# Ranks of edges within node groups: a scan on VectorE replaced by counts on TensorE

## The chip, the cores and the metric

The kernel runs on one core of a Trainium2 chip. The metric is the device time of one execution in microseconds (us). Three runs of the kernel before took 1870.42, 1867.80 and 1872.08 us, median 1870.42. The profiled execution took 1870.98 us, of which 1869.6 us lie between its first and its last instruction; the rest, 1.4 us, lies around them.

## The reference, cut to what matters

Two graph attention layers over 3125 nodes with 1024 features and 50,000 edges (`src`, `dst`, sorted by `dst`). Layer 0 starts with a layer norm and one product with a 1024 x 1024 weight:

```python
h = jnp.maximum(_layernorm(x, axis=-1), 0.0)
xp = (h @ W).reshape(N, H, C)               # H = 4 heads of C = 256
a_src = jnp.einsum('nhc,hc->nh', xp, att_src)
a_dst = jnp.einsum('nhc,hc->nh', xp, att_dst)
# layer 0: softmax over the edges of each dst, weighted sum of xp[src]
# layer 1: the same edges, but grouped by src:
rowsum = jax.ops.segment_sum(e, src, num_segments=N)
h_prime = jax.ops.segment_sum(e[:, None] * h[dst], src, num_segments=N)
```

The edges come sorted by `dst`, as layer 0 wants them. Layer 1 sums over `src`, so the kernel needs lists of the edges by `src` too, and it makes them on the chip.

## The kernel before

The kernel has three stages, each a block of instruction streams for the five engines, one behind the other: `lists_and_project` (the first stage, the only one that the change touches), `attend` (layer 0) and `collect` (layer 1).

The first stage does two jobs side by side. The dense job runs over 25 tiles of 128 nodes. For each tile ScalarE takes the statistics of the layer norm (`statistics`, L510 to L516), VectorE turns them into scale and bias (`rescale`, L677 and L679), ScalarE normalises (`normalise`, L523), TensorE transposes the tile in two halves (`transpose_h`, L590), ScalarE copies the halves out of PSUM (`keep_transposed`, L530), TensorE multiplies with the weight in two parts (`multiply`, L600), ScalarE copies the product out (`keep_xp`, L538), VectorE makes the eight attention sums of a row (`score`, L689), GpSimd splits them into three bfloat16 parts, and ScalarE starts the store of the row (`store_row`, L546).

The list job makes the lists by `src`. Nodes fall into 100 groups ("windows") of 32. The 50,176 edge places (50,000 and padding) fall into 28 chunks of 14 x 128. For every edge of a chunk the kernel wants its rank: how many earlier edges of the chunk have a `src` in the same window. With the rank it places the edge into a run of 48 spots per window (`spread_chunk`), adds the runs up on TensorE (`pack_runs`, L624), keeps them (`keep_run`, L828 and L829) and scatters them to memory from GpSimd (`scatter`, L464).

The ranks come from `rank_chunk` on VectorE: a chunk of window numbers is read from memory on all of 100 partitions (`load_chunk`, L385), partition w marks the edges of window w (L781), a scan counts them up (L785, 1792 columns), two small operations keep where each window's run begins (L787, L789), and a product leaves the count at the marked edges alone (L793). `add_ranks` on TensorE (L613) then sums over the windows, which turns the ranks to one edge per partition. `spread_chunk` builds the 0/1 table of edges by window (`of_window`, L810), and from the ranks the spots (L813 to L819).

The order of the work is written out by hand, one instruction stream per engine; a loop over the tiles i is unrolled in each ("step i"). `chunks_of(i)` deals the 28 chunks to 24 steps, so that steps -1, 5, 11 and 17 get two and all others to step 22 one. VectorE ranks the chunks of i in step i, TensorE turns their ranks in step i+1, VectorE spreads and TensorE packs them in step i+2, VectorE keeps their runs in step i+3. An engine takes its instructions strictly in this order, so whatever stands behind one that waits is late too. TensorE's stream of one step is

```python
transpose_h(i + 1, 0); multiply(i, 0)
transpose_h(i + 1, 1); multiply(i, 1)
for c in chunks_of(i - 1): add_ranks(c)
for c in chunks_of(i - 2): pack_runs(c)
```

and VectorE's is `keep_run`s, `spread_chunk`s, `rescale(i + 2)`, `rank_chunk`s, in step 6 the list by `dst` (L725 to L742), in steps 17 to 24 a product for layer 1 (L836), and `score(i)`. The list by `dst` is transposed by TensorE in step 7 (`turn_lists`, L635) and copied by ScalarE (L573, L575), and TensorE goes on only then.

Of the kernel before, what the change touches and what calls it, by code (L numbers as in the profile page):

```python
# [130 lines left out]
def build(nc, x, src, dst, w0, att_src, att_dst, bias, w1, a1, out):  # L131
# [5 lines left out]
    win_d = dram("edge_windows", [1, EPAD], BF16)  # L137
# [6 lines left out]
    with ExitStack() as ctx:  # L144
        ident = ctx.enter_context(nc.sbuf_tensor("ident", [P, P], F32))
        flag = ctx.enter_context(nc.sbuf_tensor("flag", [1, 1], I32))
        with ExitStack() as sparse:
# [11 lines left out]
            with ExitStack() as layer0:  # L159
# [12 lines left out]
                lists_and_project(nc, x, src, dst, w0, att_src, att_dst, w1, a1, pack_d, last_d, win_d, va_d,  # L172
# [9 lines left out]
def lists_and_project(nc, x, src, dst, w0, att_src, att_dst, w1, a1, pack_d, last_d, win_d, va_d, list_d,  # L182
# [3 lines left out]
    AHEAD = 3  # L186
# [3 lines left out]
    ROOT = float(D) ** 0.5  # L190
    with ExitStack() as ctx:
# [31 lines left out]
        win16 = sb("win16", [EQ, LEN], BF16)  # L223
# [3 lines left out]
        chunk = [sb(f"chunk{k}", [NWP, CW], BF16) for k in range(AHEAD)]  # L227
        mine = [sb(f"mine{k}", [NWP, CW], F16) for k in range(2)]
        running = sb("running", [NWP, CW], F16)
        placed = [sb(f"placed{k}", [NWP, CW], F16) for k in range(2)]  # L230
# [17 lines left out]
        ones16 = sb("ones16", [P, 1], F16)  # L248
# [15 lines left out]
        win_T = sb("win_T", [P, BLK], F16)  # L264
        high_T = sb("high_T", [P, BLK], F16)
# [6 lines left out]
        windows_i = sb("windows_i", [P, NWP], I32)  # L272
        spots = sb("spots", [P, SPAN], F16)
        of_window = [sb(f"of_window{k}", [P, CB, NWP], F16) for k in range(2)]
        at_spot = sb("at_spot", [P, CB, SPAN], F16)
        parts = [sb(f"parts{k}", [P, CB, 2, SPAN], F16) for k in range(2)]
# [7 lines left out]
        nought = ctx.enter_context(nc.psum_tensor("nought", [P, HALF], F32))  # L284
# [33 lines left out]
        win_done = sem("win_done")  # L318
        win_out = sem("win_out")
# [14 lines left out]
        chunk_in = [sem(f"chunk_in{k}") for k in range(AHEAD)]  # L334
        chunk_used = sem("chunk_used")
        scanned = sem("scanned")
        placed_done = sem("placed_done")
        ranked = sem("ranked")
        field_math = sem("field_math")
        place_math = sem("place_math")  # L340
        spread_done = sem("spread_done")
# [21 lines left out]
        def packed_at(c):  # L363

            n = c - group(c)[0]
            return aux[1][0:NWP, 2 * n * SPAN:2 * (n + 1) * SPAN]

        @block.sync
        def _(sp):
# [9 lines left out]

            def load_chunk(c):  # L380
                if c == 0:
                    sp.wait_ge(win_out, 16 * EJ)
                if c >= AHEAD:
                    sp.wait_ge(chunk_used, c - AHEAD + 1)
                sp.dma_start(chunk[c % AHEAD][:, :], win_d[0:1, c * CW:(c + 1) * CW].to_broadcast([NWP, CW]))\  # L385
                    .then_inc(chunk_in[c % AHEAD], 16)

# [20 lines left out]
            sp.wait_ge(win_done, 1)  # L408
            for j in range(EJ):
                sp.dma_start(in_blocks(win_d[0, :], j), win16[:, j * P:(j + 1) * P]).then_inc(win_out, 16)  # L410
# [11 lines left out]
            for c in range(AHEAD):  # L422
                load_chunk(c)
            sp.dma_start(a_bc[:, :, :].rearrange("p k n -> p (k n)"), a1.to_broadcast([P, 2 * D])).then_inc(a1_in, 16)
            for i in range(2, TILES):
                load(i)
                for c in chunks_of(i - 3):
                    if c + AHEAD < CHUNKS:
                        load_chunk(c + AHEAD)
# [10 lines left out]
        def _(pool):  # L440
# [15 lines left out]
            pool.iota(windows_i[:, :], pattern=[[1, NWP]], base=0, channel_multiplier=0).then_inc(iota_set, 1)  # L456
# [44 lines left out]
        def _(act):  # L501
# [37 lines left out]

            def store_row(i):  # L540
# [14 lines left out]
            act.activation(win_T[:, :], aux[0][:, 0:BLK], ACT.Copy).then_inc(parts_kept, 1)  # L555
            act.activation(pay_T[:, :], aux[1][:, 0:BLK], ACT.Copy).then_inc(parts_kept, 1)
            statistics(1)
            normalise(1)
            for i in range(TILES):
                if i + 1 < TILES:  # L560
                    keep_transposed(i + 1, 0)
                if i + 2 < TILES:
                    statistics(i + 2)
                if i + 1 < TILES:
                    keep_transposed(i + 1, 1)
                if i + 2 < TILES:
                    normalise(i + 2)
                if i >= 1:
                    store_row(i - 1)
                keep_xp(i)  # L570
                if i == LIST_STEP + 1:
# [4 lines left out]
                        .then_inc(list_kept, 1)  # L576
            act.wait_ge(va_turned, 1)
# [6 lines left out]
        def _(pe):  # L584
# [20 lines left out]
            def add_ranks(c):  # L605
                pe.wait_ge(placed_done, c + 1)
                pe.wait_ge(parts_kept, 3)
                first, _ = group(c)
                if first >= 1:
                    pe.wait_ge(spread_done, first)  # L610
                for i in range(CB):
                    col = (c - first) * CB + i
                    last = pe.matmul(aux[0][:, col:col + 1], placed[c % 2][:, i * P:(i + 1) * P], ones16[0:NWP, :],  # L613
                                     start=True, stop=True)
                last.then_inc(ranked, 1)

            def pack_runs(c):
# [5 lines left out]
                for i in range(CB):  # L623
                    last = pe.matmul(packed_at(c), of_window[c % 2][:, i, :],  # L624
                                     parts[c % 2][:, i, :, :].rearrange("p k n -> p (k n)"),
# [3 lines left out]
            def turn_lists(ranks, runs):  # L629
                pe.wait_ge(list_ready, 3)  # L630
                pe.wait_ge(spread_done, ranks)
# [17 lines left out]
            pe.wait_ge(consts, 1)  # L649
            for i in range(TILES):  # L650
# [9 lines left out]
                for c in chunks_of(i - 1):  # L660
                    add_ranks(c)
# [7 lines left out]
        def _(dve):  # L669
# [30 lines left out]
            def split_edges():  # L700
# [6 lines left out]
                dve.tensor_copy(win16[:, :], part_i[1][:, :]).then_inc(win_done, 1)  # L707
# [53 lines left out]
            def fields():  # L761


                dve.wait_ge(parts_kept, 3)
# [8 lines left out]
                then(dve.tensor_scalar(way0[:, :], field_T[:, :], float(SPAN + 1), -1.0, ALU.mult, ALU.add),  # L773
                     field_math)

            def rank_chunk(c):

                dve.wait_ge(chunk_in[c % AHEAD], 16 * (c // AHEAD + 1))
                if c >= 2:
                    dve.wait_ge(placed_done, c - 1)  # L780
                then(dve.tensor_scalar(mine[c % 2][:, :], chunk[c % AHEAD][:, :], wid[0:NWP, :], None, ALU.is_equal),  # L781
                     chunk_used)
                if c >= 1:
                    dve.wait_ge(placed_done, c)
                then(dve.tensor_tensor_scan(running[:, :], mine[c % 2][:, :], nought[0:NWP, 0:1].to_broadcast([NWP, CW]),  # L785
                                            0.0, ALU.add, ALU.max), scanned)
                then(dve.scalar_tensor_tensor(out=bases[:, c + 1:c + 2], in0=running[:, CW - 1:CW],  # L787
                                              scalar=bases[:, c:c + 1], in1=full[:, :], op0=ALU.add, op1=ALU.min), scanned)
                then(dve.scalar_tensor_tensor(out=starts[:, c:c + 1], in0=bases[:, c:c + 1], scalar=sign[0:NWP, :],  # L789
                                              in1=region0[0:NWP, :], op0=ALU.mult, op1=ALU.add), scanned)  # L790
                if c >= 2:
                    dve.wait_ge(ranked, c - 1)
# [2481 lines left out]
```

## Time and profile before

| | us |
|---|---|
| median of three runs | 1870.42 |
| profiled execution | 1870.98 |
| its span, first to last instruction | 1869.6 |
| TensorE busy | 1513.0 (81%) |
| VectorE busy | 1225.3 (66%) |
| GpSimd busy | 1032.5 (55%) |
| ScalarE busy | 449.8 (24%) |

The page's forty slices of 46.7 us show three stretches. In the first eleven slices (the first stage, to about 512 us) VectorE is at nine tenths, TensorE at seven to nine, ScalarE at two to three, and the DMA engines at two to three behind the loading at the start. From there on the DMA engines are at nine tenths and the others below them, with GpSimd (which issues the gathers) at seven. A busy share says little where an engine's work is pipelined, as TensorE's is; the waits and the order in time say more, and the sections below go by these.

### The profile page before, as it was taken

The numbers are of one execution on the slowest core, as the hardware profiler recorded it, in microseconds if no ns is written. First come the engines' busy times: TensorE is split into PE (matmuls) and PEld (weight loads), VectorE is DVE, ScalarE is ACT, GpSimd is POOL, SyncE is SP. The second block draws the span as 40 slices with busy tenths as digits, with TensorE's granted clock in tenths as the row PEclk, the third lists the DMA queues.
The fourth block names the chain that finished last, engine by engine and source line by source line (L and its number), as shares of the span: only waits on it lengthen the run. The fifth ranks groups of instructions, "written<-read, shape, count | busy, mean of one in ns | idle before, by whom it ended". The sixth has DMA issues, their size and how long they took to land. (4 is left out here: it accounts for less than half of the span.)

```text
span 1869.6 us, 29067 instructions
## 1 busy us (share of the span) xinstructions
PE 1513.0 (81%) x11057; PEld 808.4 (43%) x11057; DVE 1225.3 (66%) x2827; ACT 449.8 (24%) x768; POOL 1032.5 (55%) x1062
## 2 busy tenths in 40 slices
PE   4797999977638777777777787738999999999996
PEld 2353544543314444444444444403554455554554
DVE  3999999998746777777777777734444444444442
ACT  3232332333001212221222122122222222222222
POOL 1121212121277777777777765067777777777760
PEclk9898899989858889898988878968999999999998
DMA  7232332232199999999999999289999999999981
GB/s 245 78 95 71 95 100 77 81 118 76 55 400 399 399 404 387 401 408 391 403 405 396 404 396 352 104 319 408 408 403 398 397 404 403 400 398 408 406 351 58
DMA packets 170583, 556.15 MB, mean 297 GB/s; under 512 B 32161, under 2 KB 37144, under 8 KB 170080
## 3 DMA queue, kind: packets, MB, share of 16 engines
q0 software_dynamic: 128128, 418.07, 57.1%
q1 hardware_dynamic: 38708, 122.21, 18.0%
q10 hardware_dynamic: 3600, 13.93, 2.0%
q8 instruction: 90, 1.47, 0.3%
q14 instruction: 57, 0.47, 0.1%
HBM read 547.51 MB, written 54.98 MB: 322 GB/s over the span
## 5 line engine op out<-in xcount | busy, mean ns | idle before, releaser
L1119 POOL DMA_INDIRECT ring<-layer_rows,idx x360 | 388.8, 1080 | 147.9 <-issue 103.0
L1700 POOL DMA_INDIRECT ring<-layer_rows,idx x368 | 378.7, 1029 | 112.1 <-issue 110.0
L600 PE MATMUL mm<-w_sb,hT 128*128 128x512 f32 x800 | 361.7, 606 | 0.0
L1249 PE MATMUL acc<-ring,weight 128*32 128x256 f32 (+1 forms) x3600 | 300.1, 444 | 4.7 <-DVE weight L1391 4.7
L600 PEld LDWEIGHTS mm<-w_sb,hT 128*128 128x128 f32 x800 | 152.8, 196 | 174.3 <-issue 174.3
L1762 PE MATMUL acc<-ring,weight 128*32 128x512 f32 x1568 | 197.3, 610 | 32.8 <-ACT weight L1710 32.7
L1249 PEld LDWEIGHTS acc<-ring,weight 128*32 128x32 f32 (+1 forms) x3600 | 143.4, 129 | 113.3 <-issue 63.4
L477 POOL CAST row_l<-asd 128x4 bf16<-128x4 f32 x25 | 4.8, 191 | 336.3 <-DVE asd L689 336.3
L1356 DVE TENSOR_REDUCE highest<-wide 128x4 f32<-128x512 f32 x125 | 85.1, 681 | 148.7 <-PE wide L1203 147.9
L1844 DVE TENSOR_TENSOR weight<-neg_al,ring 128x128 f32<-128x128 f32 x100 | 29.1, 291 | 232.5 <-DMA ring<-layer_rows,idx 209.5
L1794 PE MATMUL mm_l<-w_high,hT_high 128*128 128x512 f32 x400 | 165.3, 413 | 1.8 <-DVE y L1876 1.8
L1796 PE MATMUL mm_l<-w_high,hT_low 128*128 128x512 f32 x400 | 158.5, 396 | 0.0
L1795 PE MATMUL mm_l<-w_low,hT_high 128*128 128x512 f32 x400 | 158.3, 396 | 0.0
L1710 ACT ACTIVATE weight<-weight 128x128 f32<-128x128 f32 x125 | 38.7, 310 | 450.2 <-DVE weight L1849 445.7
L1129 ACT ACTIVATE score_T<-turned 128x128 bf16<-128x128 f32 (+1 forms) x125 | 34.3, 274 | 344.5 <-PE turned L1185 327.8
L785 DVE TENSOR_TENSOR_SCAN running<-mine,nought 100x1792 f16<-100x1792 f16 x28 | 108.8, 3887 | 1.0
L1762 PEld LDWEIGHTS acc<-ring,weight 128*32 128x32 f32 x1568 | 43.8, 110 | 129.7 <-issue 129.7
L1794 PEld LDWEIGHTS mm_l<-w_high,hT_high 128*128 128x128 f32 x400 | 75.2, 188 | 56.0 <-issue 38.2
L1185 PE MATMUL turned<-ident,ring 128*12 128x128 bf16 x450 | 30.5, 232 | 76.7 <-DMA ring<-layer_rows,idx 62.9
L689 DVE CUSTOM_DVE_ANT_0 prod<-row_l,att_bc 128x256 f32<-128x256 f32 x200 | 84.8, 424 | 10.0 <-issue 2.5
L1796 PEld LDWEIGHTS mm_l<-w_high,hT_low 128*128 128x128 f32 x400 | 75.3, 188 | 18.2
L1795 PEld LDWEIGHTS mm_l<-w_low,hT_high 128*128 128x128 f32 x400 | 75.6, 189 | 15.1
(282 smaller groups left out, 2318.1 us busy)
## 6 DMA issues: line engine op xcount, KB each, us to landing
layer_rows<-row_l ACTq DMA_DIRECT2D x25, 544.0 KB
layer_rows<-row_l SPq DMA_DIRECT2D x25, 544.0 KB, 6.6
x<-xb SPq DMA_DIRECT2D x25, 512.0 KB
x1t<-x SPq DMA_DIRECT2D x25, 512.0 KB, 8.8
xt<-in_x_dram SPq DMA_DIRECT2D x24, 512.0 KB, 5.8
xb<-in_x_dram SPq DMA_DIRECT2D x24, 512.0 KB, 11.2
own<-layer_rows SPq DMA_DIRECT2D x24, 512.0 KB
out_dram<-y SPq DMA_DIRECT2D x24, 512.0 KB
```

What stands on the lines that cost most here:

```text
L600: last = pe.matmul(mm[k][:, f * HALF:(f + 1) * HALF], hT[k][:, c, :], w_sb[:, c, f * HALF:(f + 1) * HALF], start=c == 0, stop=c == KC - 1)
L689: dve.tensor_tensor_reduce(out=prod[:, :], in0=row[k][:, h * C:(h + 1) * C], in1=att_bc[:, j, h * C:(h + 1) * C], scale=1.0, scalar=0.0, o ...
L785: then(dve.tensor_tensor_scan(running[:, :], mine[c % 2][:, :], nought[0:NWP, 0:1].to_broadcast([NWP, CW]), 0.0, ALU.add, ALU.max), scanned)
L1119: pool.indirect_dma_start(out=ring[:, t % 2, blocks(c), :][:, q, :], out_offset=None, in_=lines_of(table0), in_offset=bass.IndirectOffsetO ...
L1249: last = pe.matmul(acc[t % 2][k * n:(k + 1) * n, h, :], by[:, k, h, :], ring[:, t % 2, blocks(c), h * C:(h + 1) * C][:, k, :], start=c == ...
L1356: then(dve.tensor_reduce(highest[:, c, :], wide[r % 2][:, :, :], AX_X, ALU.max), maxed)
L1700: pool.indirect_dma_start(out=fetched(t, c)[:, q, :], out_offset=None, in_=lines_of(table1), in_offset=bass.IndirectOffsetOnAxis(ap=idx, a ...
L1710: act.activation(weight[t % 2][:, c, :], weight[t % 2][:, c, :], ACT.Exp).then_inc(weighed, 1)
L1762: last = pe.matmul(acc[t % 2][q * wide:(q + 1) * wide, f * HALF:(f + 1) * HALF], weight[t % 2][:, c, q * wide:(q + 1) * wide], fetched(t, ...
L1794: pe.matmul(mm[:, cols], hT_high[:, c, :], w_high[:, c, cols], start=c == 0, stop=False)
L1795: pe.matmul(mm[:, cols], hT_high[:, c, :], w_low[:, c, cols], start=False, stop=False)
L1796: last = pe.matmul(mm[:, cols], hT_low[:, c, :], w_high[:, c, cols], start=False, stop=c == KC - 1)
```

## The change

The ranks are counted another way. The 0/1 table `of_window` (now four buffers of 128 x 14 x 100) is built by ScalarE (`mark_chunk`): for each of the chunk's 14 columns of 128 edges, one activation squares the difference of a line of window numbers and the edge's own, with the edge's number as a bias per partition; one more over all 1400 columns takes relu(1 - square), which is 1 where the difference was 0. TensorE (`count_up`) multiplies the table with a fixed triangular 0/1 matrix `before`, 14 products of 100 columns added up in PSUM: for each partition and window, how many edges of the window lie on lower partitions. ScalarE copies these counts out of PSUM (`keep_counts`). VectorE (`spread_chunk`) multiplies the table with them, adds the halves, compares the 14 window numbers of a partition with each other under a mask of what is earlier, and sums both with one reduction over 64 terms: the rank. `rank_chunk`, `load_chunk`, the window numbers in memory (L410) and the table on VectorE (L810) go. Two more columns of ones in `parts` give the runs' lengths with `pack_runs`, so that the two small operations on where runs begin move to `keep_run`.

```diff
+            def mark_chunk(c):
+                if c >= AHEAD:
+                    act.wait_ge(packed_done, c - AHEAD + 1)
+                for i in range(CB):
+                    act.activation(of_window[c % AHEAD][:, i, :], windows[:, :], ACT.Square,
+                                   bias=neg_win[:, c * CB + i:c * CB + i + 1]).then_inc(squared, 1)
+                act.wait_ge(squared, CB * (c + 1))
+                marks = of_window[c % AHEAD][:, :, :].rearrange("p b w -> p (b w)")
+                act.activation(marks, marks, ACT.Relu, bias=one[:, :], scale=-1.0).then_inc(marked, 1)
+            def keep_counts(c):
+                act.wait_ge(counted_up, end)
+                if c >= AHEAD:
+                    act.wait_ge(spread_done, c - AHEAD + 1)
+                act.activation(counts[c % AHEAD][:, :], counted_at(c), ACT.Copy).then_inc(counts_kept, 1)
...
                 if i + 2 < TILES:
                     statistics(i + 2)
+                for c in chunks_of(i - 1)[:1]:
+                    mark_chunk(c)
                 if i + 1 < TILES:
                     keep_transposed(i + 1, 1)
                 if i + 2 < TILES:
                     normalise(i + 2)
+                for c in chunks_of(i - 1)[1:]:
+                    mark_chunk(c)
                 if i >= 1:
                     store_row(i - 1)
                 keep_xp(i)
...
+                for c in chunks_of(i - 1):
+                    keep_counts(c)
...
-            def add_ranks(c):
-                pe.wait_ge(placed_done, c + 1)
+            def count_up(c):
+                pe.wait_ge(marked, c + 1)
                 first, _ = group(c)
                 if first >= 1:
-                    pe.wait_ge(spread_done, first)
+                    pe.wait_ge(counts_kept, first)
                 for i in range(CB):
-                    last = pe.matmul(aux[0][:, col:col + 1], placed[c % 2][:, i * P:(i + 1) * P], ones16[0:NWP, :],
-                                     start=True, stop=True)
-                last.then_inc(ranked, 1)
+                    last = pe.matmul(counted_at(c), before[:, :], of_window[c % AHEAD][:, i, :], start=i == 0, stop=i == CB - 1)
+                last.then_inc(counted_up, 1)
...
-                then(dve.tensor_tensor(of_window[k][:, :, :], along(win_T[:, cols], NWP), across(windows[:, :], NWP),
-                                       ALU.is_equal), place_math)
-                dve.wait_ge(ranked, end)
+                then(dve.tensor_tensor(terms[:, :, FOLD:FOLD + CB], along(win_T[:, cols], CB),
+                                       across(win_T[:, cols], CB), ALU.is_equal), place_math)
+                dve.wait_ge(counts_kept, c + 1)
+                dve.tensor_tensor(looked[:, :, :], of_window[c % AHEAD][:, :, :], across(counts[c % AHEAD][:, :], NWP),
+                                  ALU.mult).then_inc(looked_up, 1)
+                then(dve.tensor_tensor(terms[:, :, FOLD:FOLD + CB], terms[:, :, FOLD:FOLD + CB], earlier[:, :, :],
+                                       ALU.mult), place_math)
+                then(dve.tensor_tensor(terms[:, :, 0:FOLD], looked[:, :, 0:FOLD], looked[:, :, FOLD:NWP], ALU.add),
+                     place_math)
+                then(dve.tensor_reduce(rank[:, :], terms[:, :, :], axis=AX_X, op=ALU.add), place_math)
...
-                for c in chunks_of(i):
-                    rank_chunk(c)
```

Two places show how the instructions now stand. The first is ScalarE in step 6, one of the steps with two chunks to mark. Before, with `xt` the tile that comes in, `hT` its transposed halves and `row_l` the row that goes out:

```order
L530 ACTIVATE hT<-tp 128x512
L510 ACTIVATE unread,shift_m<-xt 128x1024
L513 ACTIVATE unread,var_l_0<-xt,shift_m 128x1024
L516 ACTIVATE std_l_0<-var_l_0,eps 128x1
L530 ACTIVATE hT<-tp 128x512
L523 ACTIVATE ht<-xt,nbias_l_0,rstd_l_0 128x1024
L546 DMA layer_rows<-row_l_1 128x1088
L538 ACTIVATE row_l_0<-mm 128x1024
```

Now the same step (from the statistics' last instruction on), in the new line numbers; L538 and L542 are `mark_chunk`, L549 is `keep_counts`:

```order
L506 ACTIVATE std_l_0<-var_l_0,eps 128x1
L538 ACTIVATE of_window<-windows,neg_win 128x100 x14
L542 ACTIVATE of_window<-of_window,one 128x1400
L520 ACTIVATE hT<-tp 128x512
L513 ACTIVATE ht<-xt,nbias_l_0,rstd_l_0 128x1024
L538 ACTIVATE of_window<-windows,neg_win 128x100 x14
L542 ACTIVATE of_window<-of_window,one 128x1400
L557 DMA layer_rows<-row_l_1 128x1088
L528 ACTIVATE row_l_0<-mm 128x1024
L549 ACTIVATE counts<-aux 128x100 x2
```

One table stands between the statistics and the copy of the second half; the second one stands between the normalisation and the copy of the product.

The second place is VectorE behind the keeping of a run, in any step with one chunk. Before, the spread of one chunk, the rescaling of a tile, and the rank of another chunk (L793 follows):

```order
L810 TENSOR_TENSOR of_window<-win_T,windows 128x1400
L813 TENSOR_TENSOR place_f<-aux,way 128x14
L814 TENSOR_TENSOR place<-place_f,way 128x14
L815 TENSOR_TENSOR at_spot<-place,spots 128x672
L817 TENSOR_TENSOR parts<-at_spot,high_T 128x14x48
L819 TENSOR_TENSOR parts<-at_spot,low_T 128x14x48
L677 RECIPROCAL rstd_l_1<-std_l_1 128x1
L679 SCALAR_TENSOR_TENSOR nbias_l_1<-shift_m,rstd_l_1 128x1
L781 TENSOR_SCALAR mine<-chunk,wid 100x1792
L785 SCALAR_TENSOR_TENSOR running<-mine,nought 100x1792
L787 SCALAR_TENSOR_TENSOR bases<-running,bases,full 100x1
L789 SCALAR_TENSOR_TENSOR starts<-bases,sign,region 100x1
```

Now the same, with `looked` the table times the counts and `rank_terms` the 64 terms of a rank; the score follows directly:

```order
L799 TENSOR_TENSOR rank_terms<-win_T 128x14x14
L802 TENSOR_TENSOR looked<-of_window,counts 128x1400
L804 TENSOR_TENSOR rank_terms<-rank_terms,earlier 128x14x14
L807 TENSOR_TENSOR rank_terms<-looked 128x14x50
L809 TENSOR_REDUCE rank<-rank_terms 128x14
L810 TENSOR_TENSOR place_f<-rank,way 128x14
L811 TENSOR_TENSOR place<-place_f,way 128x14
L812 TENSOR_TENSOR at_spot<-place,spots 128x672
L816 TENSOR_TENSOR parts<-at_spot,high_T 128x14x48
L818 TENSOR_TENSOR parts<-at_spot,low_T 128x14x48
L692 RECIPROCAL rstd_l_1<-std_l_1 128x1
L694 SCALAR_TENSOR_TENSOR nbias_l_1<-shift_m,rstd_l_1 128x1
```

The rescaling, for which ScalarE's normalisation waits, stands behind a longer spread; the five instructions of the rank behind it are gone.

## Rows read from the trace of the kernel before

**Rows 1.** Busy time in the stretch of steps 1 to 24, with TensorE's granted clock.
```profile
60.00:498.00 438.00, 396.66 (x1701) 201.65 (x1701) 410.27 (x896) 133.73 (x203) 87.36 (x147) 0.94 0.27 85
```
Its columns: stretch, length, then busy time (and instructions) of TensorE, its weight loads, VectorE, ScalarE and GpSimd, granted clock, DMA share, GB/s.

**Rows 2.** TensorE in order of time: start, duration, instruction, idle time before it.
```profile
59.06 1.11 PE L590 MATMUL tp<-ident,ht 128*128 128x128 f32 x4 [1.01 <-ACT ht L523]
...
212.12 0.62 PE L590 MATMUL tp<-ident,ht 128*128 128x128 f32 x4
...
226.76 0.49 PE L613 MATMUL aux<-ones,placed 100*128 100x1 f16 x14
227.11 0.83 PE L624 MATMUL aux<-parts,of_window 128*100 128x96 f16 x14
227.78 0.62 PE L590 MATMUL tp<-ident,ht 128*128 128x128 f32 x4
...
294.70 0.51 PE L613 MATMUL aux<-ones,placed 100*128 100x1 f16 x14 [3.81 <-DVE parts L819]
...
498.02 0.81 PE L624 MATMUL aux<-parts,of_window 128*100 128x96 f16 x14
```

**Rows 3.** For whom TensorE waited in steps 1 to 24: us, times, longest.
```profile
PE aux L613 <- DVE parts L819: 23.3, 8, 5.1
PE aux L635 <- DVE parts L819: 9.0, 1, 9.0
PE tp L590 <- ACT ht L523: 7.4, 3, 6.7
PE aux L613 <- ACT loc L575: 1.6, 1, 1.6
```

**Rows 4.** Short stretches of TensorE alone: length, busy time, granted clock.
```profile
292.00:296.00 4.00, 1.30 (x25) 0.65 0.04 15
...
440.00:444.00 4.00, 3.06 (x36) 1.00 0.37 144
```

**Rows 5.** VectorE in order of time, steps 5 and 6.
```profile
152.47 0.42 DVE L689 CUSTOM_DVE_ANT_0 prod<-row_l,att_bc 128x256 f32<-128x256 f32 x1
...
156.43 0.19 DVE L828 COPY run<-aux 100x48 f32<-100x48 f32 x1
...
156.79 1.60 DVE L810 TENSOR_TENSOR of_window<-win_T,windows 128x1400 f16<-128x1400 f16 x1
...
161.52 0.16 DVE L677 RECIPROCAL rstd_l<-std_l 128x1 f32<-128x1 f32 x1
...
161.80 0.69 DVE L781 TENSOR_SCALAR mine<-chunk,wid 100x1792 f16<-100x1792 bf16 x1
...
167.97 0.48 DVE L725 TENSOR_SCALAR field<-pulled 100x640 int32<-100x640 int32 x1
```

**Rows 6.** VectorE's product of two 16-bit tiles: count, busy us, mean ns.
```profile
L793 DVE TENSOR_TENSOR placed<-running,mine 100x1792 f16<-100x1792 f16 x28 | 30.6, 1092 | 1.0
```

**Rows 7.** ScalarE in order of time.
```profile
19.54 0.50 ACT L554 ACTIVATE sw_T<-aux 128x392 int32<-128x392 f32 x1 [3.71 <-PE aux L646]
19.93 0.49 ACT L555 ACTIVATE win_T<-aux 128x392 f16<-128x392 f32 x1
...
44.34 1.06 ACT L510 ACTIVATE unread<-xt 128x1024 bf16<-128x1024 f32 x1 [17.14 <-DMA xt<-in_x_dram]
...
215.72 0.29 ACT L516 ACTIVATE std_l<-var_l,eps 128x1 f32<-128x1 f32 x1
...
221.80 1.24 ACT L523 ACTIVATE ht<-xt,nbias_l,rstd_l 128x1024 f32<-128x1024 f32 x1 [1.12 <-DVE nbias_l L679]
```

**Rows 8.** Issue of the load for which ScalarE waits at 44.34.
```profile
26.80 0.43 SPq L378 DMA_DIRECT2D xt<-in_x_dram  x1
```

**Rows 9.** Issues by line in the first stage: count, KB each.
```profile
chunk<-edge_windows SPq DMA_DIRECT2D x28, 350.0 KB
```

**Rows 10.** VectorE's first instruction of the second stage.
```profile
511.87 0.06 DVE L1479 MEMSET eps<- 128x1 f32 x1 [6.84 <-PEq L191]
```

More of the change, by code:

```diff
@@ L226, in lists_and_project @@
         last_bc = sb("last_bc", [NWP, EPAD // PULL], BF16)
[L227 to L230, printed above, removed]
+        before = sb("before", [P, P], F16)
+        earlier = sb("earlier", [P, CB, CB], F16)
+        counts = [sb(f"counts{k}", [P, NWP], F16) for k in range(AHEAD)]
+        looked = sb("looked", [P, CB, NWP], F16)
+        terms = sb("rank_terms", [P, CB, FOLD + CB], F16)
+        rank = sb("rank", [P, CB])
         bases = sb("bases", [NWP, CHUNKS + 1])
@@ L264, in lists_and_project @@
         win_T = sb("win_T", [P, BLK], F16)
+        neg_win = sb("neg_win", [P, BLK])
+        one = sb("one", [P, 1])
         high_T = sb("high_T", [P, BLK], F16)
@@ L333, in lists_and_project @@
         near_cleared = sem("near_cleared")
[L334 to L338, printed above, removed]
+        marked = sem("marked")
+        counted_up = sem("counted_up")
+        counts_kept = sem("counts_kept")
         field_math = sem("field_math")
         place_math = sem("place_math")
+        squared = sem("squared")
+        looked_up = sem("looked_up")
         spread_done = sem("spread_done")
@@ L623, in pack_runs, with turn_lists @@
                 for i in range(CB):
-                    last = pe.matmul(packed_at(c), of_window[c % 2][:, i, :],
-                                     parts[c % 2][:, i, :, :].rearrange("p k n -> p (k n)"),
+                    last = pe.matmul(packed_at(c), of_window[c % AHEAD][:, i, :], parts[c % 2][:, i, :],
                                      start=i == 0, stop=i == CB - 1)
                 last.then_inc(packed_done, 1)
-            def turn_lists(ranks, runs):
+            def turn_lists(tables, runs):
                 pe.wait_ge(list_ready, 3)
-                pe.wait_ge(spread_done, ranks)
+                pe.wait_ge(counts_kept, tables)
                 pe.wait_ge(runs_done, runs)
@@ L772, in fields @@
                 then(dve.tensor_scalar(way[:, :], field_T[:, :], -2.0, 1.0, ALU.mult, ALU.add), field_math)
[L773 to L792, printed above, removed]
-                dve.tensor_tensor(placed[c % 2][:, :], running[:, :], mine[c % 2][:, :], ALU.mult)\
-                    .then_inc(placed_done, 1)
@@ L796, in spread_chunk, with along, across @@
+                then(dve.tensor_scalar(way0[:, :], field_T[:, :], float(SPAN - 1), None, ALU.mult), field_math)
+            def along(line, n):
+                return line.rearrange("p (b o) -> p b o", o=1).to_broadcast([P, CB, n])
+            def across(line, n):
+                return line.rearrange("p (a n) -> p a n", a=1).to_broadcast([P, CB, n])
             def spread_chunk(c):
                 k = c % 2
-                first, end = group(c)
                 cols = slice(c * CB, (c + 1) * CB)
-                def along(line, n):
-                    return line.rearrange("p (b o) -> p b o", o=1).to_broadcast([P, CB, n])
@@ L814, in spread_chunk @@
+                then(dve.tensor_reduce(rank[:, :], terms[:, :, :], axis=AX_X, op=ALU.add), place_math)
+                then(dve.tensor_tensor(place_f[:, :], rank[:, :], way[:, cols], ALU.mult), place_math)
                 then(dve.tensor_tensor(place[:, :], place_f[:, :], way0[:, cols], ALU.add), place_math)
@@ L825, in keep_run @@
                 dve.wait_ge(packed_done, end)
+                then(dve.scalar_tensor_tensor(out=starts[:, c:c + 1], in0=bases[:, c:c + 1], scalar=sign[0:NWP, :],
+                                              in1=region0[0:NWP, :], op0=ALU.mult, op1=ALU.add), place_math)
+                then(dve.scalar_tensor_tensor(out=bases[:, c + 1:c + 2], in0=packed_at(c)[:, COUNTED:COUNTED + 1],
+                                              scalar=bases[:, c:c + 1], in1=full[:, :], op0=ALU.add, op1=ALU.min),
+                     place_math)
                 if c >= 2:
@@ L840, in _ @@
             dve.memset(eps[:, :], LN_EPS).then_inc(eps_set, 1)
-            then(dve.memset(ones16[:, :], 1.0), consts)
-            then(dve.memset(nought[:, 0:1], 0.0), consts)
+            for k in range(2):
+                then(dve.memset(parts[k][:, :, COUNTED:COUNTED + 2], 1.0), consts)
             rescale(0)
@@ L866, in _ @@
             then(dve.tensor_copy(nid[:, :], nid_i[:, :]), consts)
+            then(dve.memset(one[:, :], 1.0), consts)
             split_edges()
@@ L870, in _ @@
             fields()
-            for c in chunks_of(-1):
-                rank_chunk(c)
             dve.wait_ge(weights_in, 16 * (KC + 2))
```

78 lines of the change are left out of this document (33 added, 45 removed).

## The prediction

> **What bounds the kernel now.** I read the busy times by stretch first, then TensorE in order of time, then the list of waits, then VectorE and ScalarE in order of time. The first stage, steps 1 to 24, runs from 59.06 to 498.02 us, 439.0 us [rows 2]. In it VectorE is busy 410.3 of 438 us and ScalarE 133.7 [rows 1]. TensorE's 396.7 us overstate it, since they count some work at half clock, yet it is as near a bound as VectorE. A step with one chunk, at full clock and without a wait, takes TensorE 15.66 us (212.12 to 227.78); in it the ranks take 0.35 (226.76 to 227.11), the packing 0.67, and the two halves (226.76 - 212.12) / 2 = 7.32 each [rows 2]. VectorE's parts of such a step are a score of 3.96 us (152.47 to 156.43), a kept run of 0.36, a spread of 4.73 (156.79 to 161.52), a rescaling of 0.28 and a rank of 6.17 (161.80 to 167.97): 15.50 us [rows 5]. So the two are level, and whatever VectorE gets on top (a second chunk, the list by dst, the products for layer 1) becomes a wait of TensorE. These waits come to 23.3 + 9.0 + 7.4 + 1.6 = 41.3 us, all but the last two kinds for VectorE's spread [rows 3].
>
> They cost twice. After the 3.81 us of idle before 294.70 [rows 2] the granted clock is 0.65 over the four microseconds around it, which is partly the lower level of 1.2 GHz; where TensorE lacked only 0.94 of 4 us it kept 1.00, 2.4 GHz [rows 4]. Of the 439.0 us, 23 bare steps take 360.2, the last without transposes 13.8, and the second chunks (3 ranks at 0.35, 4 packings at 0.67) 3.7: 377.7. With the waits that is 419.0. The 20.0 left are half clock and the transposes of the lists. I put them on seven slow stretches, the start of step 1 and the longer waits: 2.8 us each.
>
> **The change part by part.** *Work on TensorE.* The 14 products of a count have 100 columns, the 14 of a packing 96, which take 0.67 us; so a count costs 0.70 where a rank cost 0.35. Bounds: 0.35, as before, and 0.9. Steps 1 to 24 hold 26: +9.1 us, on the path in every step in which TensorE is not waiting.
>
> *A table on ScalarE (new).* An activation of one column with a bias takes 0.29 us (L516), one of 1024 columns 1.06, one of 392 columns 0.50 [rows 7]: 0.89 ns a column. So 100 columns with a bias take 0.38 us. Two copies without a wait between them started 0.39 us apart at 0.50 each [rows 7], an overlap of 0.11; no row shows it where the second one has a bias. With it 14 squares take 3.8, without it 5.3. The relu over 1400 columns takes 0.29 + 1.24 = 1.53. A table is 5.4 us, bounds 3.7 (the bias free of cost) and 6.9. The 28 of them, 151 us, lie on an engine with 300 us idle: what counts is where they stand.
>
> *VectorE.* The rank goes, 6.17 us a chunk, and the table, 1.64. An instruction of one column takes 0.16 (L677) [rows 5], so 0.15 is fixed; the table ran 1400 columns at 1.04 ns each [rows 5], the product of two 16-bit tiles with unit steps at 0.53 ns [rows 6]. New in a spread: the look-up (1400 columns), the fold (700) and the mask (196), all 16-bit with unit steps in a row, at 0.53: 0.89 + 0.52 + 0.26; the comparison (196, one operand repeated per element) and the reduction (896) at 1.04: 0.36 + 1.08; five gaps of 0.04. That is 3.3, and the spread takes 4.73 - 1.64 + 3.3 = 6.4 us. At 1.04 throughout it takes 7.6. I take the first: the product is the nearest row in type and step, though its operands are flat. The Trainium skill (DVE Microarchitecture Reference, section 5.1 on performance modes) says that two 16-bit sources run two elements a cycle even where a row of one is read again and again, but one a cycle where a single element is repeated; by it the look-up keeps 0.89, and the sum stays; without it the first rival below holds. No run here shows a row read again. The two small operations on a run's place move to its keeping: 0.36 becomes 0.8. VectorE's step is 3.96 + 0.8 + 6.4 + 0.28 = 11.4 us instead of 15.50.
>
> *A step with one chunk*, counted from TensorE's first transpose: the statistics end at 3.9 (215.72 + 0.29 - 212.12), the table at 9.3, the second half's copy (512 columns, 0.6 at those rates) at 9.9. VectorE has the row at about 0: score 4.0, run 4.8, spread 11.2, rescaling 11.5, and ScalarE's normalisation, 1.24 [rows 7], ends at 12.8. TensorE wants it at 16.0: 3.2 us of cover, no wait.
>
> *Two tables* (steps 6, 12, 18): the second starts behind the normalisation and ends at 12.8 + 5.4 = 18.2. TensorE wants to count it at 14.6 + 0.7 = 15.3: a wait of 2.9. Behind the table on ScalarE are queued the row's store, the copy of the product and so VectorE's score. Three times: 8.7.
>
> *Two spreads* (steps 7, 13, 19): VectorE ends them at 4.0 + 0.8 + 12.8 = 17.6, TensorE wants to pack at 15.3, and the normalisation adds 0.2: 2.5. In steps 13 and 19: 5.0. In step 7 TensorE wants the lists copied by ScalarE, which stands behind the normalisation (19.1), the product's copy (1.06) and two copies of 500 columns (0.6 each): 21.4, and TensorE has turned the lists at about 16.2 (ten transposes at a quarter of the 0.62 for four [rows 2]): 5.2. The list by dst itself is hidden: in step 6 VectorE waits for ScalarE anyway.
>
> *The last tile's load* made the longest wait of its kind, 6.7 [rows 3]. Its table now stands between the statistics and the normalisation, while VectorE's spread no longer delays it: 6.
>
> The waits come to 8.7 + 5.0 + 5.2 + 6 = 24.9 instead of 41.3: -16.4. Slow stretches: the start, steps 7 and 22, and one of the five waits of 2.5 to 2.9: four instead of seven, 11.2 instead of 20.0: -8.8.
>
> *The start.* Step 1 began at 59.06, behind two ranks. Now it begins behind the third tile's statistics and two tables. That tile was issued at 26.80 and landed at 44.34 [rows 7, 8]; three reads of 350 KB ahead of it on the queue [rows 9] go. Bounds: no gain, and 6 us (a third of 17.5); I take 4.5, so 39.8. Then statistics 2.8 (the 3.9 above less four transposes and a copy), table 5.4, copy 0.6, normalisation 1.24, table 5.4, counts 1.4: 56.6, -2.5. With no gain in the load, 61.1.
>
> *The end.* The last run is kept 0.5 later. The second stage starts when all engines have stopped (511.87, after 6.84 idle [rows 10]), so the rest of the program moves as a whole.
>
> Sum: +9.1 - 16.4 - 8.8 - 2.5 + 0.5 = -18.1 us. Against the profiled 1870.98 that is 1852.9; the median of the runs is 0.6 lower: **1852 us**.
>
> **The rivals.** *One element a cycle.* Look-up, fold and mask at 1.04 ns: 1.2 more a spread. Three steps with two spreads lose 2.4 each, three with two tables 1.2 each, and one more stretch turns slow, 2.8: +13.6, 1866. For it: the table ran so. Against it: there an element was repeated along the row, here none is.
>
> *No overlap.* A table of 6.9: +1.5 at two places of the start, in three steps and in step 22, and the waits of 2.9 become 4.4, which lowers the clock once or twice: +12, 1864. Against it: the overlap of 0.11 at the rows.
>
> *A bias that costs nothing.* A table of 3.7: -1.7 at the same six places, 1842.
>
> *ScalarE becomes what is waited for* (the slower side). If each small activation costs the full 0.50 of the 392 columns, a table takes 8.5 us, +3.1: the six places lose 18.6 and three more stretches turn slow, 8.4: +27, or 1879. It decides from a table of 7.5, 0.42 us an activation. For it: 14 pieces of 100 columns pay the fixed 0.29 each time. Against it: 0.50 was mostly columns. The Trainium skill (ScalarE: Activation LUTs, section on rules for kernel authors) sends relu and multiplications to VectorE, not ScalarE; by it this move loses, as 5.4 us against VectorE's 1.64 bears out for the engine's time. For the kernel's time it holds only from the point just named; below it the sum stands.
>
> **How the numbers follow.** Chances: forecast (1846 to 1860) 0.58, free bias 0.12, no overlap 0.12, one element a cycle 0.10, ScalarE in front 0.08. The range 1840 to 1867 takes in all but the last and the far ends. A change under 0.2%, 3.7 us, cannot be told from none. Faster: the first two, nearly all of the third and half of the fourth, 0.86; same 0.06; slower, the last, 0.08.
>
> **What would show it.** A table (14 squares and a relu) of 5.4 us from first start to end; squares 0.27 apart; the look-up at 0.89 us; counts 0.70 apart from the packing; VectorE at about three quarters in single steps, which take 16.0; TensorE's waits at the counts of steps 6, 12, 18 (2.9), the packings of 13 and 19, the list copies of 7, and the last load in 22. The forecast is wrong if single steps show waits at all, if a table takes over 7 us, or if the second stage does not move with the first.

## The result and the profile after

The changed kernel takes 1838.93 us (median of four runs, 1836.72 to 1844.20) against 1869.11 for the kernel before, a ratio of 0.9845 (95% interval 0.9814 to 0.9875). That is 30 us less, where the prediction had 18. The profiled execution's span fell from 1869.6 to 1836.4 us.

The same stretch as [rows 1], and one that ends with the shortened stage; columns as there:

```profile
60.00:498.00 438.00, 391.66 (x1712) 202.79 (x1710) 316.06 (x962) 269.62 (x613) 72.82 (x165) 0.95 0.22 77
60.00:470.00 410.00, 390.58 (x1709) 202.57 (x1707) 303.93 (x913) 268.96 (x612) 58.88 (x145) 0.98 0.20 70
```

VectorE went from 410 us of busy time to 304 in 410 us, ScalarE from 134 to 269, and TensorE is now busy for 391 of 410: it alone bounds the stage.

TensorE in order of time: the last count and first transposes of the start, a step with one chunk, steps 12 and 13, step 19, and the stage's last product (answering [rows 2]):

```profile
53.92 1.35 PE L630 MATMUL aux<-of_window,before 128*128 128x100 f16 x14 [6.06 <-ACT of_window L542]
55.06 1.08 PE L608 MATMUL tp<-ident,ht 128*128 128x128 f32 x4
...
212.76 0.62 PE L608 MATMUL tp<-ident,ht 128*128 128x128 f32 x4
...
227.39 0.80 PE L630 MATMUL aux<-of_window,before 128*128 128x100 f16 x14
228.02 0.81 PE L640 MATMUL aux<-parts,of_window 128*100 128x98 f16 x14
228.67 0.51 PE L608 MATMUL tp<-ident,ht 128*128 128x128 f32 x3
...
262.57 0.81 PE L630 MATMUL aux<-of_window,before 128*128 128x100 f16 x14 [2.56 <-ACT of_window L542]
263.22 1.23 PE L640 MATMUL aux<-parts,of_window 128*100 128x98 f16 x14
...
282.48 0.66 PE L608 MATMUL tp<-ident,ht 128*128 128x128 f32 x4 [0.23 <-ACT ht L513]
...
380.81 0.81 PE L640 MATMUL aux<-parts,of_window 128*100 128x98 f16 x14
382.60 0.85 PE L640 MATMUL aux<-parts,of_window 128*100 128x98 f16 x14 [0.98 <-DVE parts L818]
384.26 0.66 PE L608 MATMUL tp<-ident,ht 128*128 128x128 f32 x4 [0.81 <-ACT ht L513]
...
469.17 0.81 PE L640 MATMUL aux<-parts,of_window 128*100 128x98 f16 x14
```

A single step takes 228.67 - 212.76 = 15.91 us without a wait; its count takes 0.63 (228.02 - 227.39). The stage's products end at 469.98 instead of 498.83, 28.85 us earlier.

For whom TensorE waited in steps 1 to 24 (us, times, longest), answering [rows 3]; the four waits for `of_window` are those of steps 6, 12, 18 and 22, the one for `loc` is that of step 7:

```profile
PE aux L630 <- ACT of_window L542: 12.5, 4, 4.8
PE aux L630 <- ACT loc L591: 4.8, 1, 4.8
PE tp L608 <- ACT ht L513: 1.0, 2, 0.8
PE aux L640 <- DVE parts L818: 1.0, 1, 1.0
```

Together 19.3 us, where there were 41.3. ScalarE in that single step ([rows 7] had no table), and VectorE's new part of a spread in place of the compare in [rows 5]; start and duration lead each row:

```profile
216.35 0.29 ACT L506 ACTIVATE std_l<-var_l,eps 128x1 f32<-128x1 f32 x1
216.56 3.85 ACT L538 ACTIVATE of_window<-windows,neg_win 128x100 f16<-128x100 f16 x14
220.44 1.46 ACT L542 ACTIVATE of_window<-of_window,one 128x1400 f16<-128x1400 f16 x1
...
224.19 1.24 ACT L513 ACTIVATE ht<-xt,nbias_l,rstd_l 128x1024 f32<-128x1024 f32 x1 [1.81 <-DVE nbias_l L694]
```
```profile
126.30 0.89 DVE L802 TENSOR_TENSOR looked<-of_window,counts 128x1400 f16<-128x1400 f16 x1
127.11 0.25 DVE L804 TENSOR_TENSOR rank_terms<-rank_terms,earlier 128x196 f16<-128x196 f16 x1
127.40 0.53 DVE L807 TENSOR_TENSOR rank_terms<-looked 128x700 f16<-128x700 f16 x1
127.96 1.09 DVE L809 TENSOR_REDUCE rank<-rank_terms 128x14 f32<-128x896 f16 x1
```

A table takes 221.90 - 216.56 = 5.34 us; the normalisation ends 12.67 us into the step.

### The profile page after: what moved, and what is told of

It is laid out like the page before. It is cut to its first block and busy times, and to the rows that moved or that the text cites. A ratio compares the mean times of both kernels' runs of the same rounds, so it can differ in the third digit from the quotient of the medians.

```text
span 1836.4 us, 29511 instructions
## 1 busy us (share of the span) xinstructions
PE 1513.9 (82%) x11057; PEld 812.8 (44%) x11057; DVE 1108.8 (60%) x2857; ACT 598.6 (33%) x1217; POOL 1005.6 (55%) x1062
## 3 DMA queue, kind: packets, MB, share of 16 engines
q1 hardware_dynamic: 35180, 112.07, 16.4%
## 5 line engine op out<-in xcount | busy, mean ns | idle before, releaser
L618 PE MATMUL mm<-w_sb,hT 128*128 128x512 f32 x800 | 357.0, 600 | 0.0
L538 ACT ACTIVATE of_window<-windows,neg_win 128x100 f16<-128x100 f16 x392 | 107.9, 363 | 0.0
L1799 PEld LDWEIGHTS mm_l<-w_low,hT_high 128*128 128x128 f32 x400 | 76.1, 190 | 15.3
```

Of the source, the lines that this page charges most:

```text
L538: act.activation(of_window[c % AHEAD][:, i, :], windows[:, :], ACT.Square, bias=neg_win[:, c * CB + i:c * CB + i + 1]).then_inc(squared, 1)
L618: last = pe.matmul(mm[k][:, f * HALF:(f + 1) * HALF], hT[k][:, c, :], w_sb[:, c, f * HALF:(f + 1) * HALF], start=c == 0, stop=c == KC - 1)
L1799: pe.matmul(mm[:, cols], hT_high[:, c, :], w_low[:, c, cols], start=False, stop=False)
```

## The experiments

All start from the changed kernel and are set against it: 1839 us, products of the first stage ending at 469.98. The ratios are to the kernel before.

**e1: the scan put back as dead work.** In VectorE's step, behind `rescale(i + 2)`:

```
+ for c in chunks_of(i):
+     then(dve.tensor_tensor_scan(running, zeros, nought..., 0.0, ALU.add, ALU.max), scanned)
```

> The changed kernel with dead work on VectorE: per chunk one scan over 100 x 1792 zeros, the instruction that the change removed (3.89 us in the kernel before), at the place where the ranks stood. Counts, tables on ScalarE and the dropped transfers stay as changed. Theory (the gain is VectorE's relief: its step goes from 11.4 back to 15.3 us, so its lateness comes back as waits of TensorE, with the clock stretches behind them): about 36 us more, 1875 us, TensorE waiting 40 to 46 us in steps 1 to 24, and the time above that of the kernel before by about the 7 us that the counts cost more than the ranks did. Rival (the gain came from the 10 MB of transfers and the chain from scan to rank that are gone, VectorE's load as such does not matter): 1839 to 1845 us, waits near 19 us.

Measured: 1875.94 us, 1.0045 (1.0033 to 1.0058). TensorE waits 41.9 us in steps 1 to 24. The first two rows are its two largest waits there, the other two what ScalarE's normalisation waited for in the same stretch, in e1 and in the changed kernel (count, busy us, mean ns, idle us ahead):

```profile
PE aux L634 <- ACT of_window L546: 35.6, 6, 9.0
PE aux L634 <- ACT loc L595: 5.6, 1, 5.6
```
```profile
L517 ACT ACTIVATE ht<-xt,nbias_l,rstd_l 128x1024 f32<-128x1024 f32 x22 | 27.2, 1238 | 73.8 <-DVE nbias_l L698 73.8
```
```profile
L513 ACT ACTIVATE ht<-xt,nbias_l,rstd_l 128x1024 f32<-128x1024 f32 x22 | 27.2, 1238 | 55.4 <-DVE nbias_l L694 55.4
```

So the gain is VectorE's relief. The list of waits names ScalarE's table, on which nothing was changed; the normalisation ahead of it waits 18 us longer for VectorE. The name in a wait is the last link, not the cause.

**e2: the dropped transfers put back** (28 reads of 350 KB, nothing reads them).

> The changed kernel with the dropped transfers put back as dead work: the row of groups written to memory in four pieces, and the 28 reads of 350 KB back in their old places of the queue; nothing reads them. Theory (the transfers delayed only the third x tile at the start, 39.00 us against 44.34): step 1 starts 4 to 5 us later, the time is 1843 to 1844 us, the waits of steps 2 to 24 and the stages behind stay. Rival 1 (the transfers cost nothing, the tile comes early for another reason): 1839 us. Rival 2 (the about 4 us that the later stages of the changed kernel were shorter in the profile come from the traffic): 1848 us, with the second stage again 710 us long from its first to the third stage's first gather, against 706.6.

Measured: 1842.60 us, 0.9865 (0.9848 to 0.9881). The third x tile in the changed kernel and here, and step 1 here:

```profile
39.00 1.06 ACT L500 ACTIVATE unread<-xt 128x1024 bf16<-128x1024 f32 x1 [11.26 <-DMA xt<-in_x_dram]
```
```profile
43.56 1.06 ACT L524 ACTIVATE unread<-xt 128x1024 bf16<-128x1024 f32 x1 [15.43 <-DMA xt<-in_x_dram]
```
```profile
59.62 1.08 PE L632 MATMUL tp<-ident,ht 128*128 128x128 f32 x4
```

The tile is 4.56 us later than at 39.00, step 1 4.56 later than at 55.06, and the products end 4.60 later, at 474.58. The transfers were worth the start and nothing else. The time is not the 1848 of rival 2, and the second stage, from its first gather to the third's, is 706.7 us long, as without them: rival 2 falls.

**e3: the table built by VectorE again**, where the ranks stood:

```
+ for c in chunks_of(i):     # in VectorE's step, a step ahead of the count
+     dve.tensor_tensor(of_window[c % AHEAD], along(win_T[:, cols], NWP), across(windows, NWP),
+                       ALU.is_equal).then_inc(marked, 1)
- mark_chunk(c)              # in ScalarE's, both places
```

> The changed kernel with the 0/1 table built by VectorE again (the compare of 1.6 us a chunk, at the place where the ranks stood, a step ahead of its count); the counts, the look-up and the rest stay. Theory (VectorE has 4.5 us free in a single step, while the table on ScalarE makes the waits of steps 1, 6, 12, 18 and part of 22): the waits at the counts of the second tables go (7.8 us), step 1 starts about 6 us earlier, step 7 loses up to 4 us more at the list copies: about 12 us less, 1827 us. Rival (the move to ScalarE is what gains, VectorE at 13 us a step is late again in the double steps): 1841 to 1846 us.

Measured: 1830.80 us, 0.9795 (0.9780 to 0.9811), against 0.9845 for the changed kernel in the result and 0.9854 (0.9829 to 0.9880) when it was timed again in e9: 9 to 11 us faster, where about 12 were expected. Waits in steps 1 to 24:

```profile
PE aux L626 <- ACT loc L587: 8.8, 1, 8.8
PE tp L604 <- ACT ht L513: 5.8, 6, 3.1
PE aux L636 <- DVE parts L814: 1.8, 2, 1.2
```

The waits at the counts are gone and step 1 starts 4.8 us earlier (50.27), but step 7 waits 8.8 and the last tile's load, which held up step 22's count, now holds up its normalisation and the transposes behind it (3.1). So this part of the change, the move to ScalarE, loses by itself. The Trainium skill (ScalarE: Activation LUTs, rules for kernel authors) gives relu and multiplication to VectorE; here, with one compare on VectorE in place of the squares and the relu, that holds for the whole kernel, not only for the engine's time.

**e4: each table's relu run three times.**

> The changed kernel with the relu of each table run three times in place (1 - (1 - m) is m again), so a table takes about 8.2 us instead of 5.34. Theory (single steps have 3.2 us of cover; only the two tables of the start, the second tables of steps 6, 12, 18 and the table of step 22 are on the path): 6 times 2.9 = 17.4 us and one to three more slow stretches: 1859 to 1865 us, and no waits in single steps. Rival 1 (ScalarE is the bound of every step): 26 times 2.9 = 75 us, 1914 us. Rival 2 (ScalarE's time is hidden altogether, the waits at the counts are not its doing): 1839 us.

Measured: 1862.65 us, 0.9972 (0.9963 to 0.9982), in the theory's range. A single step and the wait of step 6, and that wait in the changed kernel:

```profile
220.61 0.62 PE L612 MATMUL tp<-ident,ht 128*128 128x128 f32 x4
...
236.53 0.62 PE L612 MATMUL tp<-ident,ht 128*128 128x128 f32 x4
...
163.53 1.35 PE L634 MATMUL aux<-of_window,before 128*128 128x100 f16 x14 [6.62 <-ACT of_window L546]
```
```profile
155.03 0.81 PE L630 MATMUL aux<-of_window,before 128*128 128x100 f16 x14 [2.57 <-ACT of_window L542]
```

The single step still takes 15.92 us with a table of 8.3. In step 6 both tables grow by 2.92, 5.84 together, and the wait by 4.05 (6.62 - 2.57): the rest, 1.79, is what ScalarE idled ahead of that step's normalisation in the changed kernel (1.82, the row at 148.48 under e7).

**e5: the last tile's 53 rows loaded as 48 and 5.**

> The changed kernel with the load of the last x tile (53 rows) issued in two pieces, 48 rows and 5 rows, nothing else. In the changed kernel it was issued at 415.28 us and ScalarE had it at 427.62, 12.3 us, which leaves TensorE waiting 4.76 us in step 22, with a slow stretch of about 3 us behind. Theory (53 rows in one load are badly spread over the DMA engines): the tile lands some 7 us earlier, the wait and the stretch go, 7 to 8 us less, 1831 us. Rival (it is late because it queues behind 512 KB of layer 1's weights, issued just ahead): lands as late as before, 1839 us.

Measured: 1832.00 us, 0.9798 (0.9778 to 0.9819); the products end at 462.12, 7.9 us earlier. Issue of the tile's load and ScalarE's start on it, first in the changed kernel, then here (the first piece):

```profile
415.28 0.29 SPq L384 DMA_DIRECT2D xt<-in_x_dram  x1
...
427.62 1.06 ACT L500 ACTIVATE unread<-xt 128x1024 bf16<-128x1024 f32 x1 [10.24 <-DMA xt<-in_x_dram]
```
```profile
414.71 0.43 SPq L385 DMA_DIRECT2D xt<-in_x_dram  x1
```
```profile
419.17 1.06 ACT L503 ACTIVATE unread<-xt 128x1024 bf16<-128x1024 f32 x1 [2.24 <-DMA xt<-in_x_dram]
```

4.5 us instead of 12.3, behind the same weights on the queue; the rival falls. The Trainium skill (DMA: Bandwidth & Descriptors, section on why a DMA increments its semaphore by 16) says that a transfer uses the largest number of engines up to 16 that divides the outermost size of both its sides; that size is the rows here, so one engine for 53 and sixteen for 48. The two times agree with it; no row here counts the engines.

**e6: the lists turned in the middle of step 7**, and copied ahead of the normalisation.

> The changed kernel with the lists turned in the middle of step 7 instead of its end, and copied by ScalarE ahead of the normalisation; the wait for the copies stays ahead of the count. Theory (the 4.84 us in step 7 are ScalarE's order: the copies stand behind a normalisation that waits for VectorE's two spreads): the wait and its slow stretch of about 3 us go, 1 to 2 us come back at the packing of the second spread: 6 us less, 1833 us. Rival (TensorE would wait as long for VectorE's second spread anyway): a wait of 4 to 5 us at the packing of step 7, 1838 to 1840 us.

Measured: 1833.69 us, 0.9816 (0.9798 to 0.9834), as expected. The wait of 4.84 became one of 0.81 at step 8's first transposes.

**e7: VectorE's rescaling ahead of its spreads.**

> The changed kernel with VectorE's rescaling (0.28 us) issued ahead of its spreads instead of behind them. Theory (in double steps ScalarE's normalisation, and with it the second table and the list copies, wait for VectorE's spreads, 6.25 us each, which stand ahead of the rescaling): the waits of steps 6 and 12 fall from 2.6 to about 1 us, that of step 7 from 4.84 to 1.4, some packings and counts gain waits under 1 us, about 5 us less, 1834 us. Rival (the second tables are late by ScalarE's own work alone): waits as they were, 1839 us.

Measured: 1833.71 us, 0.9813 (0.9796 to 0.9831). Waits in steps 1 to 24:

```profile
PE aux L630 <- ACT of_window L542: 11.5, 5, 7.6
PE aux L640 <- DVE parts L818: 3.1, 5, 1.2
PE aux L630 <- ACT loc L591: 1.2, 1, 1.2
```

Step 7 fell from 4.84 to 1.2, as expected. Of the 11.5, step 22 has 7.6 and step 18 2.3; steps 6 and 12 are left with 0.64 each. What ScalarE idled ahead of the normalisation in the changed kernel, in steps 6, 12 and 18, and the statistics of step 18:

```profile
148.48 1.24 ACT L513 ACTIVATE ht<-xt,nbias_l,rstd_l 128x1024 f32<-128x1024 f32 x1 [1.82 <-DVE nbias_l L694]
...
256.03 1.24 ACT L513 ACTIVATE ht<-xt,nbias_l,rstd_l 128x1024 f32<-128x1024 f32 x1 [1.81 <-DVE nbias_l L694]
...
348.91 1.06 ACT L500 ACTIVATE unread<-xt 128x1024 bf16<-128x1024 f32 x1 [1.49 <-DMA xt<-in_x_dram]
...
357.70 1.24 ACT L513 ACTIVATE ht<-xt,nbias_l,rstd_l 128x1024 f32<-128x1024 f32 x1 [0.30 <-DVE nbias_l L694]
```

The waits fell by about these idle times: 1.9 us in steps 6 and 12, 0.33 in step 18. In steps 6 and 12 the second table was late because the normalisation ahead of it waits for a spread. In step 18 ScalarE itself was ready only 0.30 us before VectorE, as its statistics had waited 1.49 us for the x tile, so there was little to gain. Step 22 gave 2.8 back: TensorE came to it earlier, while the last tile took as long to land as before. Two instructions moved ahead of a spread are worth about 5 us.

**e8: all of it** (the first two tables and the second one of each double step on VectorE, lists in the middle, last load split).

> The changed kernel with the tables of the first two chunks and every second table of a double step built by VectorE (a compare of 1.6 us, where the ranks stood), the other 23 on ScalarE as changed; the lists turned in the middle of step 7; and the last tile's load in two pieces. Theory (all three waits are separate and add): the start earlier by about 5 us, no waits at counts, 27 us less than the changed kernel, 1812 us, first stage's products ending near 443 us. Rival (VectorE, at 13 us and more in the steps with a compare, hands the waits back at the packings): 1822 to 1828 us.

Measured: 1817.62 us, 0.9727 (0.9706 to 0.9747): 22 us faster than the changed kernel and some 50 than the one before, between the two expectations. The waits left:

```profile
PE aux L657 <- DVE parts L835: 3.8, 3, 2.4
PE tp L622 <- ACT ht L525: 2.8, 4, 0.8
```

The products end at 446.83, 23.2 us earlier: 5.1 from the start, 12.7 fewer waits, 5.6 less slow clock (8.5 to 2.9, counted as below), which makes 23.4. The 2.4 is the packing of step 7, late by VectorE's second spread, and the clock fell behind it; this the theory left out, and here the rival had its share.

**e9: the changed kernel again, e10: each count computed twice.**

> The changed kernel itself, unedited, timed beside the next one and the kernel before, so that the small steps of the other runs have a base of their own. Expected by every theory: 1837 to 1841 us, a ratio of 0.984 to 0.985 to the kernel before, the waits of steps 6, 7, 12, 18 and 22 as in its first profile. Open: whether the wait of 2.6 us in step 12 again lowers the clock and those of steps 6 and 18 do not, and how long the second stage is this time (706.6 us in its first profile, 710.2 in that of the kernel before).

> The changed kernel with each count computed twice over (28 products instead of 14; the second pass writes the same result). Theory (TensorE is the bound of the single steps, so that what a count costs is on the path in full): 26 times 0.64 = 16.6 us, less 0.64 in each of the three steps with a second table, where the first count's doubling passes within the wait for the second: 14.7 us more, 1853 to 1854 us, and the cover of ScalarE grows. Rival (the counts lie in time in which TensorE would wait anyway): 1839 to 1842 us.

Measured: e9 1839.80 us, with the waits of the first profile again (step 22 4.57 for 4.76); e10 1848.75 us, 0.9890 (0.9867 to 0.9913), 9 us more, which neither side had. In e10 the single step takes 16.55 us (234.04 - 217.49), all of the 0.64. But the waits of the double steps fell by twice that (step 6):

```profile
157.87 1.44 PE L630 MATMUL aux<-of_window,before 128*128 128x100 f16 x28 [1.31 <-ACT of_window L542]
```

It was 2.57. VectorE's chain to the second table starts at the copy of step 5's product, and two counts, those of step 5 and the first of step 6, stand between that product and the wait. All waits together fell from 19.3 to 14.1, the slow clock from step 1 on from 8.5 to 4.8, and step 1 began 1.1 later (56.18): 16.6 + 1.1 - 5.2 - 3.7 = 8.8, and the products end 8.7 later, at 478.68. Work on the bound engine is paid in full only where that engine never waits.

## Why the prediction was right in direction and short in size

The median of 1838.93 us lies below the forecast's band of 1846 to 1860, and 1 us below the wide range's end of 1840; the prediction counted these from 1870.42 us for the kernel before, which measures 1869.11 with its fourth run. By time alone it is nearest to the rival "a bias that costs nothing" (1842), whose cause the measured table refutes; a hit there would have been luck.

The sum of the first stage, term by term. The clock's term is, over windows of 1 us from the start of step 1, TensorE's busy time times what the granted clock lacked: 18.5 us before by this count, 8.5 after.

| term | forecast | measured |
|---|---|---|
| counts dearer than ranks, 26 times | +9.1 | 26 x (0.64 - 0.35) = +7.5 |
| waits, 41.3 to ... | -16.4 (24.9) | -22.0 (19.3) |
| slow stretches | -8.8 | -10.0 |
| start of step 1 | -2.5 (56.6) | -4.0 (55.06) |
| sum | -18.6 | -28.5 (trace -28.85) |
| last run kept later | +0.5 | +0.5 (5.08 to 5.59 us of idle) |
| the later stages | 0 | -4.9 in this pair of profiles |

*Right, with e1 to e4 behind it.* The mechanism (e1), the single step without waits (15.91 for 16.0), the table (5.34 for 5.4), the squares 0.27 apart, the look-up (0.89 for 0.89), the spread (6.25 for 6.4), and the places of the waits. There were four slow stretches, at step 1 and behind steps 7, 12 and 22, as forecast. "One element a cycle" falls by the look-up: 0.89 us is [rows 6]'s rate plus the fixed part. The Trainium skill (DVE Microarchitecture Reference, section 5.1) says that a 16-bit row read again keeps two elements a cycle; this 0.89 agrees. "No overlap" and "a free bias" fall by the table's 5.34. "ScalarE in front" did not occur, but e4 shows its price: 23 to 24 us at a table of 8.3, where the prediction had 27 at 8.5, and even then the time is 0.9972 of the kernel before, not slower.

*Wrong: the waits*, by 5.6 us, of which 3.0 lie in steps 13 and 19. Steps 6, 12 and 18 came near the forecast (2.57, 2.56, 2.65 for 2.9), step 7 too (4.84 for 5.2). In step 18 a second cause, the x tile's landing, stood only 0.30 us behind the forecast one (e7); the sum had left it out. Steps 13 and 19 were to wait 2.5 each and waited 0.23 and 1.79. The step that failed is "TensorE wants to pack at 15.3": only the first of two packings stands there, whose spread is long done, and it takes 0.65 itself. In step 13 the slow stretch behind step 12's wait had made TensorE late as well, as the rows at 263.22 and 282.48 show: that stretch took 1.7 us by the count above, near the 1.56 by which the two steps differ. Step 22 waited 4.76 for 6, another 1.2 of the 5.6.

*Wrong: the count*, 0.64 for 0.70, and *the start*, by 1.5: the tile landed at 39.00 for 39.8, and each of ScalarE's pieces began before the last had ended (a table took 5.25 there, 41.66 to 46.91). The tile came 5.34 us earlier than before, and by e2 4.56 of them are the dropped transfers'.

*Wrong: the sentence on the Trainium skill's rule*, that it holds for the kernel's time only from a table of 7.5 us. By e3 the move to ScalarE lost 9 to 11 us already at 5.34; the three waits at second tables and the start, which the sum itself carried, were its price. By the prediction's own prices 7.5 is about where the whole change would have been level with the kernel before; by e4 that point was too low, as the change still gained at 8.3.

*Not shown: the 4.9 us behind the first stage.* The second stage's code is the same in all; its first gather and that of the third give 710.2 us before, 706.6 after, 707.0 in e9, and between 704.5 (e1) and 712.9 (e7) in the others. So the second stage differs by as much between profiles in which its code is the same, and nothing here ties the 4.9 us to the change. Its first gather came 28.54 us earlier (485.86 for 514.40), so "moves as a whole" stands. The gain of the medians, 30.2 us, goes with the 28.3 of the first stage.

## What to carry to other kernels

Where two engines are level, what a relieved one gives back is the other's waits and the slow clock behind them, in the few steps that hold double work; so list these steps one by one, and put the first piece of the waiting engine's own work into the sum. A move can gain as a whole with a losing part in it: undo the parts one at a time (e3). When a wait names an engine, look at what that engine itself waited for (e1, e7). A last tile of 53 rows is worth loading in two pieces (e5).

## What the runs showed of the hardware

The same wait lowers the clock in one place and not in another. In steps 6, 12 and 18 TensorE waited 2.56 to 2.67 us in five profiles (the changed kernel twice, e2, e5, e6). Five microseconds from there in the changed kernel, steps 12, 18 and 6 in this order (columns as in [rows 1]):

```profile
262.00:267.00 5.00, 4.43 (x35) 3.40 (x36) 3.29 (x15) 3.45 (x7) 0.00 (x0) 0.66 0.27 109
364.00:369.00 5.00, 4.75 (x39) 3.09 (x40) 3.49 (x17) 4.26 (x9) 0.00 (x0) 1.00 0.31 125
154.00:159.00 5.00, 3.97 (x38) 2.77 (x39) 4.39 (x17) 4.26 (x8) 0.00 (x0) 1.00 0.28 111
```

Behind step 12 it fell to the lower level in all five, behind step 18 in two (e5, e6), behind step 6 in none; 1.00 is 2.4 GHz. What tells the places apart stays open.
